# Two token pairs run half a round apart instead of side by side

### What is the reference?

```python
byte_emb = emb_byte[chars]
scale_embeds = stack([hash_tables[s][hidx[:, :, s]] for s in range(4)])      # 64 wide rows, gathered
w = softmax(einsum(byte_emb @ Wq + bq, scale_embeds) / sqrt(64))
hash_feat = silu(depthwise_conv4(einsum(w, scale_embeds)) + conv_b)
h = silu(concat[byte_emb, hash_feat, match] @ Win + b_in)
gates = sigmoid(h @ Wg + bg); drive = (1 - gates) * (h @ Wi + bi)
states = scan over time, restarted in chunks of 32 (gates, drive)
h = layer_norm(h + states @ Wo + bo)
for l in range(3): h = h + silu(h @ mlp_w[l] + mlp_b[l])
return h @ Wout + bout
```

### What does the change do?

The steps keep their instructions, shapes and buffers. Their order on each engine is new. `half(s, i, other)` takes stream s through the first part of round i (one-hot, queries, scores, weighted sum, convolution, first layer, gates, scan) and the other stream through the second part of its own latest round (centering, variance, norm, three layers, output), with steps of both in turn. GpSimd gathers for stream 1, then stream 0, and so on, and loads the index of the other stream after eight of the 32 gathers. SP loads a stream's characters ahead instead of after both stores. ScalarE loads the table set with Exp and Ln once by hand at the start of each half. There are 17 halves instead of 8 rounds.

```diff
@@ sync
-            with sp.Fori(0, N) as i:
-                for s in STREAMS:
-                    seq = i * 4 + 2 * s
...
-                for s in STREAMS:
-                    wait_now(sp, S[s], i, "out")
...
+            load(0, 0)
+            load(1, 0)
+            load(0, 1)
+            store(0, 0)
+            load(1, 1)
+            with sp.Fori(0, N - 2) as j:
+                store(1, j)
+                load(0, j + 2)
+                store(0, j + 1)
+                load(1, j + 2)
...
@@ gpsimd
+            def gathers(s, i, then=None):
+                pool.wait_ge(marked[s], i)
+                wait_before(pool, V[s], i, "wprod")
+                wait_load(pool, idx_in[s], i)
...
+                for c in range(NSCALE):
+                    if c == 1 and then is not None:
+                        rows_of_index(*then)
...
+            rows_of_index(0, 0)
+            rows_of_index(1, 0)
+            gathers(0, 0)
+            with pool.Fori(0, N - 1) as j:
+                gathers(1, j, (0, j + 1))
+                gathers(0, j + 1, (1, j + 1))
+            gathers(1, N - 1)
@@ vector (each call holds the steps of before for one stream)
+            def half(s, i, other):
+                if i is not None:
+                    features(s, i)
+                    mixed(s, i)
+                if other is not None:
+                    normed(*other)
+                if i is not None:
+                    convolved(s, i)
+                if other is not None:
+                    residual(*other, 0)
+                    residual(*other, 1)
+                if i is not None:
+                    scanned(s, i)
+                if other is not None:
+                    residual(*other, 2)
+
+            half(0, 0, None)
+            half(1, 0, (0, 0))
+            with dve.Fori(0, N - 1) as j:
+                half(0, j + 1, (1, j))
+                half(1, j + 1, (0, j + 1))
+            half(0, None, (1, N - 1))
@@ scalar (the order inside a half; the same guards and loop)
+                nc.scalar.preload_act_table_set("natural_log_exp_and_others")
+                    shares(s, i)
+                    squares(*other)
+                    roots(*other)
+                    padded(s, i)
+                    affine(*other)
+                    silu_hash(s, i)
+                    layer(*other, 0)
+                    first(s, i)
+                    layer(*other, 1)
+                    gates(s, i)
+                    layer(*other, 2)
+                    output(*other)
@@ tensor (the order inside a half; the same guards and loop)
+                    queries(s, i)
+                    centers(*other)
+                    variances(*other)
+                    turned(s, i)
+                    layer(*other, 0)
+                    features(s, i)
+                    layer(*other, 1)
+                    gates(s, i)
+                    layer(*other, 2)
+                    output(*other)
```

More of the change, by code:

```diff
@@ L305, in _, with load, store @@
             sp.wait_ge(pads, 1)
-            with sp.Fori(0, N) as i:
-                for s in STREAMS:
-                    seq = i * 4 + 2 * s
[L309 to L313, removed]
-                for s in STREAMS:
-                    wait_now(sp, S[s], i, "out")
-                    sp.dma_start(dram["h0"][bass.ds(i * 2 + s, 1), :, :].rearrange("a p t -> (a p) t"), ho[s][:, :]).then_inc(stored[s], 16)
+            def load(s, i):
+                seq = i * 4 + 2 * s
+                wait_before(sp, V[s], i, "onehot")
+                sp.dma_start(xb[s][0:D, :], dram["x"][bass.ds(seq + 1, 1), :].to_broadcast((D, T))).then_inc(x_in[s], 16)
+                sp.dma_start(xb[s][D:P, :], dram["x"][bass.ds(seq, 1), :].to_broadcast((D, T))).then_inc(x_in[s], 16)
+                wait_before(sp, TE[s], i, "feat")
+                sp.dma_start(mf[s][0:4, :, :], dram["match"][bass.ds(seq, 2), :, :].rearrange("q k t -> k q t")).then_inc(mf_in[s], 16)
+            def store(s, i):
+                wait_now(sp, S[s], i, "out")
+                sp.dma_start(dram["h0"][bass.ds(i * 2 + s, 1), :, :].rearrange("a p t -> (a p) t"), ho[s][:, :]).then_inc(stored[s], 16)
+            load(0, 0)
[8 more added lines that the diff above has]
+                load(1, j + 2)
+            store(1, N - 2)
+            store(0, N - 1)
+            store(1, N - 1)
             for s in STREAMS:
@@ L328, in _ @@
             pool.wait_ge(pads, 1)
[L329 to L347, removed]
@@ new lines, in rows_of_index @@
+            def rows_of_index(s, i):
+                pool.wait_ge(gathered[s], i * (16 * NSCALE * TB * 2))
+                pool.dma_start(index[s][:, :], dram["index"][:, bass.ds((i * 2 + s) * (NSCALE * TB * 2), NSCALE * TB * 2)]
+                               ).then_inc(idx_in[s], 16)
+            def gathers(s, i, then=None):
+                pool.wait_ge(marked[s], i)
+                wait_before(pool, V[s], i, "wprod")
+                wait_load(pool, idx_in[s], i)
+                nc.gpsimd.tensor_tensor(carrier[s][:, :], mark[s][:, :], mark[s][:, :], ALU.mult).then_inc(marked[s], 1)
+                for c in range(NSCALE):
+                    if c == 1 and then is not None:
+                        rows_of_index(*then)
+                    for t in range(TB):
+                        for q in range(2):
+                            k = (c * TB + t) * 2 + q
+                            nc.gpsimd.indirect_dma_start(
+                                out=emb[s][:, t, q, c, :], out_offset=None, in_=dram["hash_tables"],
+                                in_offset=bass.IndirectOffsetOnAxis(ap=index[s][:, k:k + 1], axis=0),
+                            ).then_inc(gathered[s], 16)
@@ L362, in _ @@
             nc.vector.tensor_scalar(half_bg[:, :], par("bg"), 0.5, None, ALU.mult).then_inc(setup_v, 1)
[L363 to L434, removed]
-                for s in STREAMS:
-                    wait_now(dve, S[s], i, "tanh")
-                    nc.vector.tensor_scalar(gate[s][:, :], keep[s][:, :], 0.5, 0.5, ALU.mult, ALU.add).then_inc(V[s].mark("gate"), 1)
-                for s in STREAMS:
-                    wait_now(dve, V[s], i, "gate")
-                    nc.vector.scalar_tensor_tensor(d0[s][:, :], gate[s][:, :], 1e-6, par("rest"), ALU.max, ALU.mult).then_inc(V[s].mark("d0"), 1)
-                    nc.vector.scalar_tensor_tensor(d1[s][:, :], gate[s][:, :], 1e-6, par("first"), ALU.max, ALU.mult).then_inc(V[s].mark("d1"), 1)
-                    nc.vector.tensor_scalar(clamped[s][:, :], gate[s][:, :], 1e-6, None, ALU.max).then_inc(V[s].mark("clamped"), 1)
-                for s in STREAMS:
-                    wait_now(dve, V[s], i, "d1")
-                    nc.vector.tensor_tensor_scan(cum[s][:, :], d0[s][:, :], d1[s][:, :], 0.0, ALU.mult, ALU.add).then_inc(V[s].mark("cum"), 1)
-                    nc.vector.tensor_scalar(keep[s][:, :], keep[s][:, :], -0.5, 0.5, ALU.mult, ALU.add).then_inc(V[s].mark("keep"), 1)
-                for s in STREAMS:
-                    wait_now(dve, V[s], i, "keep")
-                    nc.vector.scalar_tensor_tensor(fed[s][:, :], ps[s][3][0:2 * SS, :], par("bi"), keep[s][:, :], ALU.add, ALU.mult
-                                                   ).then_inc(V[s].mark("drive"), 1)
-                    nc.vector.tensor_scalar(cum[s][:, :], cum[s][:, :], 1e8, 1.0, ALU.mult, ALU.min).then_inc(V[s].mark("ratio"), 1)
-                for s in STREAMS:
-                    wait_now(dve, V[s], i, "ratio")
-                    nc.vector.tensor_tensor(fed[s][:, :], fed[s][:, :], cum[s][:, :], ALU.mult).then_inc(V[s].mark("fed"), 1)
-                for s in STREAMS:
-                    wait_now(dve, V[s], i, "fed")
-                    nc.vector.tensor_tensor_scan(states[s][0:2 * SS, :], clamped[s][:, :], fed[s][:, :], 0.0, ALU.mult, ALU.add
-                                                 ).then_inc(V[s].mark("states"), 1)
-                for s in STREAMS:
-                    wait_now(dve, S[s], i, "rstd")
-                    nc.vector.tensor_tensor(xc[s][:], xc[s][:], sq[s][:], ALU.mult).then_inc(V[s].mark("norm"), 1)
-                for l in range(NMLP):
-                    for s in STREAMS:
-                        wait_now(dve, S[s], i, f"act{l}")
-                        nc.vector.tensor_tensor(h[s][:], h[s][:], sq[s][:], ALU.add).then_inc(V[s].mark(f"res{l}"), 1)
@@ new lines, in across, with by_token, features @@
+            def across(tile):
+                return tile[:, :].rearrange("p (n o) -> p n o", o=1).to_broadcast((P, 2 * TB, NSCALE))
+            def by_token(tile):
+                return tile[:].rearrange("p q t c -> p (q t) c")
+            def features(s, i):
+                wait_load(dve, x_in[s], i, 2)
+                wait_before(dve, TE[s], i, "feat")
+                nc.vector.tensor_scalar(feat[s][D:P, 0, :], xb[s][D:P, :], par("iota", D, P), None, ALU.is_equal)
```

(225 more changed lines are left out.)

105 lines of the change are left out of this document (removed).

### Where does the old version spend its time?

The page is one execution under the profiler, slowest core; times in us unless marked ns, Lnnn a source line. Parts: engine busy times, 40 slices in busy tenths (PEclk is TensorE's granted clock), DMA queues, the critical chain, the costliest instruction groups (busy, mean ns, idle before and its releaser), DMA issues. The chain is left out here.

```text
span 6527.3 us, 87633 instructions
## 1 busy us (share of the span) xinstructions
PE 5394.0 (83%) x26599; PEld 3211.2 (49%) x26599; DVE 3196.3 (49%) x4804; ACT 3126.8 (48%) x4635; POOL 2361.4 (36%) x1678
## 2 busy tenths in 40 slices
PE   1444456299999999999999999989754799979999
PEld 1121124277777777777777777743211333333333
DVE  3545431355555555555555555532344344436666
ACT  0333332266666666666666666646411344434443
POOL 6676700255545554554545455410022122210000
PEclk9776778699999999999999999999877899989999
DMA  1111113111111111111111111101101100010000
GB/s 37 33 29 33 35 51 123 49 49 50 47 48 47 54 48 48 49 47 48 47 54 48 48 48 47 37 29 35 31 26 43 51 20 19 15 38 19 18 17 15
DMA packets 200726, 265.51 MB, mean 41 GB/s; under 512 B 79776, under 2 KB 84256, under 8 KB 199872
## 3 DMA queue, kind: packets, MB, share of 16 engines
q1 hardware_dynamic: 181600, 243.32, 12.5%
q0 software_dynamic: 18688, 17.07, 1.4%
HBM read 202.53 MB, written 57.74 MB: 40 GB/s over the span
## 5 line engine op out<-in xcount | busy, mean ns | idle before, releaser
L1385 PE MATMUL attn_logits<-attn_psi_high,attn_fq_high 128*128 128x512 f32 (+1 forms) x3072 | 1324.2, 431 | 65.1 <-POOL attn_psi_low L1100 56.1
L1100 POOL TENSOR_TENSOR attn_psi_low<-attn_psi,attn_psi_high 128x1536 fp32r<-128x1536 f32 x256 | 894.1, 3493 | 1229.4 <-ACT attn_psi_high L1177 1229.4
L1279 DVE TENSOR_REDUCE attn_nmax<-attn_logits 128x1 f32<-128x512 f32 x1024 | 705.7, 689 | 1282.4 <-PE attn_logits L1385 1274.0
L1385 PE MATMUL attn_logits<-attn_psi_high,attn_fq_low 128*128 128x512 f32 (+1 forms) x3072 | 1212.5, 395 | 0.0
L1385 PE MATMUL attn_logits<-attn_psi_low,attn_fq_high 128*128 128x512 f32 (+1 forms) x3072 | 1211.8, 394 | 0.0
L1187 ACT ACTIVATE attn_prob<-attn_logits,attn_nmax 128x512 f32<-128x512 f32 x1024 | 701.1, 685 | 824.9 <-DVE attn_nmax L1279 823.3
L1265 DVE SCALAR_TENSOR_TENSOR attn_psi<-attn_fk,attn_coef_c,attn_psi 128x512 f32<-128x512 f32 (+1 forms) x768 | 699.3, 938 | 103.6 <-POOL attn_fk L1080 52.3
L1385 PEld LDWEIGHTS attn_logits<-attn_psi_high,attn_fq_high 128*128 128x128 f32 (+1 forms) x3072 | 579.3, 189 | 328.1 <-issue 123.2
L1385 PEld LDWEIGHTS attn_logits<-attn_psi_high,attn_fq_low 128*128 128x128 f32 (+1 forms) x3072 | 577.3, 188 | 134.5
L1385 PEld LDWEIGHTS attn_logits<-attn_psi_low,attn_fq_high 128*128 128x128 f32 (+1 forms) x3072 | 584.3, 190 | 106.3 <-issue 15.1
L1336 PE MATMUL attn_turning<-sb_params_attn,attn_prob 128*128 128x128 f32 x4096 | 617.0, 273 | 5.7 <-ACT attn_prob L1187 2.1
(11 more groups left out here) (393 smaller groups left out, 7325.9 us busy)
## 6 DMA issues: line engine op xcount, KB each, us to landing
attn_raw<-qk SPq DMA_DIRECT2D x128, 128.0 KB
attn_raw<-qk SPq DMA_DIRECT2D x128, 112.0 KB
tokens<-qkv_qkv SPq DMA_DIRECT2D x16, 768.0 KB, 3.4
attn_raw<-qk SPq DMA_DIRECT2D x128, 96.0 KB
attn_raw<-qk SPq DMA_DIRECT2D x128, 80.0 KB
token_emb<-hash_tables,token_idx POOLq DMA_INDIRECT x512, 2.4
qk<-qkv_qk SPq DMA_DIRECT2D x16, 512.0 KB
attn_raw<-qk SPq DMA_DIRECT2D x128, 64.0 KB
```

The costliest lines, as they stand in the source:

```text
L1100: nc.gpsimd.tensor_tensor(psi_lo[g % 2][:, :, :], psi[g % 2][:, :, :], psi_hi[g % 2][:, :, :].bitcast(F32), ALU.subtract).then_inc(psi_low ...
L1279: nc.vector.tensor_reduce(nmax[:, g % 2, t:t + 1], L[t][:, :], AX, ALU.max, negate=True).then_inc(maxes.sem, 1)
L1385: last = nc.tensor.matmul(L[t][:, :], a[n % 2][0:w, c, tt], b[g % 2][0:w, c, :], start=c == 0 and b is psi_hi and a is fq_high, stop=c == ...
```

### How long did it take before?

| What | Value |
|---|---|
| Median of three runs | 6513.95 us |
| Profiled execution, time / span | 6528.91 / 6527.3 us |
| First / last gather of the token stage starts | 22.1 / 814.7 us |
| Busy in 100 us of its middle (300 to 400): PE, DVE, ACT, GpSimd | 47.1, 51.7, 34.6, 67.9 us |
| Granted TensorE clock there, share of full speed | 0.70 |
| Parameters of the next stage begin to load | 914.8 us |
| ScalarE table loads in the token stage | 5 places x 8 rounds, 1.28 us each |

### What was expected?

GpSimd was to bind narrowly: gathers 42.8 us plus index and carrier 1.9 make 44.7, taken as 45.2 a half; 16 halves to 745, then 36 and 31 us, stage end near 812, 97 us less: 6418 us, range 6400 to 6458.

### What happened to the run time?

Faster: a run takes 1.4% less time than it did.

The changed kernel takes 6427.86 us, median of four runs (6423.07 to 6444.83), against 6522.35 us for the kernel before in the same comparison, 94.5 us less by the medians. The ratio over the runs is 0.9863, 95% interval 0.9842 to 0.9885, which is about 89 us less, 75 to 103. The profiled execution has a span of 6443.2 us against 6527.3.

What follows compares the result with a forecast made beforehand.

Steps and rivals of the forecast that it cites:

- dependent chain through both pairs: Token stage before the change: 55.5 us from scores to scan, then 36.7 us of norm and layers, binding the 102.3 us round.
- by a hair: Token stage after the change: GpSimd's 44.7 us a half just exceeds the engines' 39 to 44; 45.2 us taken.
- engines' chain: One half after the change: 35.7 us for one pair, 3.4 for one-hot and queries, up to 4.9 for inserted VectorE steps.
- the index load and carrier: GpSimd in one half: index issue and carrier product with their gaps, about 1.9 us beside 42.8 us for 32 gathers.
- The end of the stage: Token stage: 16 halves end at 745 us, then one pair finishes alone near 812 us, against 910 before.
- norm, layers and output of the last pair alone: End of the token stage: the last pair's second part, about 31 us after its first part of 36 us.
- The strongest way to the other side: Token stage: engines wait for both pairs in turn, a half takes 53 us, kernel 6547 us; slower was given chance 0.02.

### Why was the prediction right in direction and size, and where its terms missed?

**Main cause.** The gain comes from laying one pair's norm and layers under the other pair's scores and scan. The side-by-side order needs 95.6 us a round even when neither gathers nor characters hold it up (half of the gathers left out, characters fetched early); the same work half a round apart needs 81.9 us. Up to 2.6 of these 13.7 us can come from two table loads of 1.28 us that the new order also takes out of ScalarE's norm (an estimate from the trace; no run separates them). In the changed kernel, with all gathers, the round went only from 102.3 to 92.1 us, because GpSimd's issue of gathers then binds at 46 us a half: with half of the gathers left out, the half falls to 41 us.

**What binds before: right.** The prediction said that the dependent chain through both pairs held the round and that GpSimd had about 12 us to spare. With half of the gathers left out the round of the old order stayed at 102.4 us. What it did not say is how near the gathers' loop stood: their slack was not the 11.6 us that GpSimd waited in a round, since that wait is part of a loop (64 gathers, landing, scores, weighted sum, next gathers) only some 3 us shorter than the round. Fetching the characters early, with nothing else changed, took 6.9 + 0.9 us of waiting away and gave 5.1 back as a wait for gathered rows: 99.0 us a round, 22.6 us in the stage.

**What the two parts are worth.** The offset with the characters fetched late shortens the stage by 914.8 - 852.1 = 62.7 us, the early fetch alone by 22.6, both by 86.8. The offset is the larger part, and the early fetch adds 24.1 us on top of it.

**What binds after: right, its price partly by luck.** GpSimd was predicted to bind "by a hair", at 45.2 us a half with an engines' chain of 39 to 44. Measured were 725.9 / 16 = 45.4 us on average for a set of 32 gathers (first start to last end) and 41 for the chain. The average hides that the first sets are shorter: the second products start 42.9 us after the first, and from there to 704.9 us the mean half is 46.0. Two errors partly cancelled: a gather was put at 1.34 us, as before, and came to (560.5 + 154.0) / 512 = 1.40, some 1.8 us more a half; the index load and carrier were put at 1.9 us and came to (725.9 - 714.5) / 16 = 0.7. The prediction's own terms add up to 44.7, and the 0.5 us that it put on top had no term behind it.

**The end of the stage: mis-sized.** The forecast of 6418 us is 10 us too low, and the stage's end, put near 812, came 13 us later: the last store of its output is issued at 824.9 us. Some 5 of them passed before the last pair's first products, at 749.9 instead of 745. Its first part then took 785.0 - 749.9 = 35.1 us to the scan's end, where 36 were counted. The rest is the norm, layers and output of the last pair alone: put at 31 us, with no row behind the number, they took 824.9 - 785.0 = 39.9. TensorE reads there:

```profile
786.13 1.98 PE L662 MATMUL token_ps<-token_h,sb_params_token 128*64 128x512 f32 x4 [5.72 <-DVE token_h L472]
788.04 2.08 PE L640 MATMUL token_ps<-token_h,sb_params_token 128*128 128x512 f32 x2
...
802.98 3.78 PE L656 MATMUL token_ps<-token_h,sb_params_token 128*128 128x512 f32 x4 [5.25 <-ACT token_h L549]
809.38 3.78 PE L656 MATMUL token_ps<-token_h,sb_params_token 128*128 128x512 f32 x4 [2.62 <-DVE token_h L472]
815.77 3.78 PE L656 MATMUL token_ps<-token_h,sb_params_token 128*128 128x512 f32 x4 [2.62 <-DVE token_h L472]
822.17 1.97 PE L662 MATMUL token_ps<-token_h,sb_params_token 128*64 128x512 f32 x4 [2.61 <-DVE token_h L472]
```

In the middle of the same stage:

```profile
399.21 3.78 PE L656 MATMUL token_ps<-token_h,sb_params_token 128*128 128x512 f32 x4 [3.31 <-ACT token_h L549]
...
412.08 1.98 PE L656 MATMUL token_ps<-token_h,sb_params_token 128*128 128x512 f32 x4 [0.84 <-DVE token_h L472]
```

Four passes of a layer take 1.98 us at the upper of the two clock levels, 2.4 GHz, and 3.78 us at the lower, 1.2 GHz. At the end all three layers run at the lower one; in the half shown from the middle only the first of them does. Before, both pairs ended together, TensorE idled only 0.7 to 0.9 us between layers, and the granted clock from 870.3 to 911.5 us was 0.85; with one pair alone it idles 2.6 us or more between them and the clock from 786 to 825 us is 0.63. Three layers at 1.8 us more each are 5.4 of the 8.9 us missed, and the output's passes, 1.97 us against 1.08 before, are 0.9. Besides, the other pair's last output passes (786.13) stand ahead of the last pair's next step in TensorE's order, so that this step starts at 788.04, 3.1 us after the scan. Together these are about the 8.9 us; no run took one of them away, so the split is read from the rows and not shown by an experiment.

**The strongest way to the other side** was a half of 53 us, from engines that wait for each pair in turn. It did not occur: the inserted steps of the other pair fell into gaps of VectorE, and with half of the gathers left out a half takes 41 us.

### What carries over to other kernels?

When two independent items run in step and no engine is full, compare how busy each engine is in the first and second part of the round: VectorE's 39.7 of 55.5 us against 9.7 of 36.7 here said that the parts would fit over each other. The Trainium skill, Perfetto Trace Analysis, Optimization Strategy, says that a kernel whose most-contended engine changes over time may gain from interleaving those stretches; these runs agree, with 13.7 us off a round of 95.6. Before valuing a removed wait, write down every loop that closes through the round with its length: here a second one stood 3 us behind and took back half of the characters' 6.9 us. Once the items were apart, the floor was GpSimd's issue of gathers, 32 of 1.4 us, and the last item, alone, took 39.9 us for its second part, where in the middle the other pair's work lies beside it.

### What did the runs show of the hardware?

A gather's time on GpSimd depends on what VectorE does beside it. The timeline of the changed kernel:

```profile
386.41 0.95 POOL L362 DMA_INDIRECT token_emb<-hash_tables,token_idx  x1 [0.30 <-issue]
...
388.52 2.36 DVE L429 TENSOR_TENSOR token_prod<-token_emb,token_wt 128x1024 f32<-128x1024 f32 x2
388.91 1.66 POOL L362 DMA_INDIRECT token_emb<-hash_tables,token_idx  x1 [0.31 <-issue]
...
396.52 1.90 POOL L362 DMA_INDIRECT token_emb<-hash_tables,token_idx  x1 [0.30 <-issue]
...
410.42 0.95 POOL L362 DMA_INDIRECT token_emb<-hash_tables,token_idx  x1 [0.30 <-issue]
410.80 1.23 DVE L472 TENSOR_TENSOR token_h<-token_h,token_sq 128x1024 f32<-128x1024 f32 x1 [5.25 <-ACT token_sq L556]
...
417.40 1.22 DVE L463 TENSOR_TENSOR_SCAN token_states<-token_clamped,token_fed 64x512 f32<-64x512 f32 x1
417.77 2.78 POOL L362 DMA_INDIRECT token_emb<-hash_tables,token_idx  x1 [0.30 <-issue]
```

Beside the products that read one operand from PSUM (382.42) and beside the reductions a gather takes 0.95 us. Where it starts while a long instruction with both operands in SBUF runs, it takes longer: 1.66 us in the weighted products, 1.90 in the norm at 396.38, 2.78 in the scan with the residual behind it. The overlap alone does not tell how much: a gather that ran already when the residual step started keeps 0.95 us (410.42 and 410.80), and others in this half that overlap shorter instructions or the end of one take 1.07 to 1.42. GpSimd's small carrier product shows it too: before, it took 521 ns on average, and 0.93 us where it started beside the weighted products (at 523.06); now that it does not, it takes 205 ns. The Trainium skill, SBUF — State Buffer, Who interferes with whom, says that a VectorE instruction with two SBUF inputs contends with a GpSimd instruction that reads SBUF, and that a reduction never does; this trace agrees. That this is why the mean gather grew from 1039 to 1095 ns is inferred: before, GpSimd stood still during most of the weighted products, and now it gathers beside all of them. No run took those instructions away.
